# Cross-attention on one core: the logarithm of each softmax sum is fed back as rows of the scores matmul

## The chip, the core and the metric

One core of a Trainium2 chip runs the whole program. The metric is the device time of one execution in microseconds (us); lower is better. The kernel is written engine by engine: each engine has its own list of instructions in a fixed order, and semaphores make one wait for another.

## What is computed

```python
q = split_heads(x @ w_q)                 # x: 4 batches x 2048 tokens x 640; 20 heads of 32
k, v = split_heads(text @ w_k), split_heads(text @ w_v)            # text: 120 tokens x 1024
k_ip, v_ip = split_heads(ip @ w_k_ip), split_heads(ip @ w_v_ip)    # ip: the last 8 tokens
out_text = softmax(q @ k.T / sqrt(32)) @ v
out_ip   = softmax(q @ k_ip.T / sqrt(32) + mask) @ v_ip
out = (out_text + out_ip) @ w_out + b_out + x
```

The mask depends on the token's place in a 64 x 32 grid and on four boxes per batch: the first four of the 8 keys ("dummy") are masked by -10000 where the token is in some box, the other four, one per box, where it is not in that box. There are thus two softmaxes per head and token, over 120 keys and over 8 keys, and their results are added. All is float32; matmuls that need full precision are made of two halves, `hi` (rounded to the matmul's fast float32 form, fp32r) and `lo` (the remainder), as three products.

## The kernel before

**Tiles and units.** The 8192 tokens are cut into 16 tiles `t` of 512 tokens, and the 640 features into 5 groups `g` of 128 features, which are 4 heads `j`. A unit is one (t, g): 80 in all. A first block (`keys_and_values`) computes keys, values and the mask and stores keys and values in device memory; the second (`attention`) runs the units as a software pipeline written out by hand. At step (t, g) the engines work on unit (t, g) and on units one to four steps older (`earlier(t, g, lag)`), in the order of the calls in each engine's `iteration`.

**One unit before, on TensorE (PE).** `project` makes q, 15 matmuls of 128 x 512 in five thirds. `bound` (lag 1, L637 to L639) computes the scores with tokens on partitions, four times for 128 tokens each: q as weights, a block-diagonal `kb` with all four heads' 128 keys as moving data, one matmul of 512 columns and two of 32 for the 8 ip keys. `score` (lag 3, L654) computes the text scores again with keys on partitions: weights `kst` (97 rows: three times 32 key rows, and a row of ones), moving `stack` (q_hi, q_lo, q_hi, and a row with minus the maximum of each token). `values` (L668, L671) multiplies the exponents `probs` by v, and by `ones`, which puts the softmax sums into `l_bank`. `ip_values` (lag 4, L680) adds the ip part, `turn` (L696) transposes four blocks of per-token results, and once per tile, at g = 3, `output` makes the last projection of the tile before: 5 groups of 15 matmuls of 512 columns.

**The other engines before.** VectorE (DVE) reads each quarter of `bound`: the maximum over the text keys (L918) and the ip scores with scale and mask (L922); then it normalizes (`scale_values`, three operations, `add_ip`, one, of 512 columns each). ScalarE (ACT) takes the exponents of the transposed scores (`exps`, L820, two of 1024 columns per unit), copies roundings (`q_high`, `att_high`, `x_high`, `copy_rows`), takes the reciprocal of the sums by a logarithm and an exponent (L853, L855) and the ip exponents (L861). GpSimd (POOL) makes the low halves of x and att and the normalized ip probabilities. SyncE's queue (SP) issues every DMA in program order: three of q into `stack` per unit (L551), the row of maxima (L566), loads of x, stores of the output, and new keys and values at each batch.

PE's order in a step, the two middle thirds of it left out:

```python
score(*s, 0); project(*now, 0); project(*now, 1); bound(*a, 0); bound(*a, 1)
...
values(*s); turn(t, g)
```

Of the kernel before, what the change touches and what calls it, by code (L numbers as in the profile page):

```python
# [7 lines left out]
F32 = mybir.dt.float32  # L27
F32R = mybir.dt.float32r
ALU = mybir.AluOpType
# [3 lines left out]
P = 128  # L33
# [3 lines left out]
BOXES = 4  # L37
# [9 lines left out]
STACK = 3 * DH + 1  # L47
IPROWS = 3 * J * IP
TURNED = IPROWS + J
GRID_W, GRID_H = 64, 32  # L50
assert GRID_W * GRID_H == S
# [14 lines left out]
def xattn_kernel(nc, xT, ctxT, boxes, gx, gy, ident, wq, wk, wv, wkip, wvip, wo, bo, outT):  # L66
# [5 lines left out]
    v_d = scratch("v_d", (B, TEXT, D), F32)  # L72
    vip_hi_d = scratch("vip_hi_d", (B, IP, D), F32)
    vip_lo_d = scratch("vip_lo_d", (B, IP, D), F32)

    with ExitStack() as ctx:
# [3 lines left out]
        def sem(name):  # L80
# [8 lines left out]
        mask = sb("mask", [P, TILES * RT, IP])  # L89

        x_sb = sb("x_sb", [P, 2 * G * W])

        kb = sb("kb", [P, G, J * KEYS], F32R)
        kb_lo = sb("kb_lo", [P, G, J * IP], F32R)
        kb_cleared = sem("kb_cleared")
        v_stored = sem("v_stored")
        x_loaded = [sem(f"x_loaded{k}") for k in range(G)]

        keys_and_values(nc, ctx, sb, sem, xT, x_sb, x_loaded, kb, kb_lo, kb_cleared, v_stored, ctxT, boxes, gx, gy, ident, wq, wk, wv, wkip, wvip, wo, bo,
                        wq_hi, wq_lo, wo_hi, wo_lo, bias, idn, mask,  # L100
                        kt_hi_d, kt_lo_d, v_d, vip_hi_d, vip_lo_d)
        attention(nc, ctx, sb, sem, xT, x_sb, x_loaded, kb, kb_lo, kb_cleared, v_stored, outT, wq_hi, wq_lo, wo_hi, wo_lo, bias, idn, mask,
                  kt_hi_d, kt_lo_d, v_d, vip_hi_d, vip_lo_d)


def keys_and_values(nc, ctx, sb, sem, xT, x_sb, x_loaded, kb, kb_lo, kb_cleared, v_stored, ctxT, boxes, gx, gy, ident, wq, wk, wv, wkip, wvip, wo, bo,
                    wq_hi, wq_lo, wo_hi, wo_lo, bias, idn, mask,
                    kt_hi_d, kt_lo_d, v_d, vip_hi_d, vip_lo_d):
# [3 lines left out]
    V_FILLS = 2 * B  # L112
    G_LEFT = (G + 1) // 2
    IP_PARTS = (slice(0, G_LEFT * P), slice(G_LEFT * P, D))
    assert B * D <= G * W
    with ExitStack() as temp:
# [8 lines left out]
        v_sb = x_sb[0:TEXT, G * W:G * W + B * D].rearrange("p (b n) -> p b n", b=B)  # L125
# [40 lines left out]
        with nc.Block() as block:  # L166
            @block.sync
            def _(sp):
# [34 lines left out]
                for b in range(B):  # L203
                    sp.wait_ge(value_read, 2 * (b + 1))
                    sp.dma_start(v_d[b, :, :], v_sb[:, b, :]).then_inc(v_stored, 16)
# [911 lines left out]
```

## Time and profile before

| | |
|---|---|
| median of 3 runs | 1102.23 us (1102.11 to 1102.68) |
| profiled execution, span from the first to the last instruction | 1100.3 us |
| PE busy, share of the span | 98% |
| DVE | 61% |
| ACT | 42% |
| POOL | 31% |
| DMA queue q1, share of 16 engines | 61.3% |
| mean granted TensorE clock | 0.993 of full |

The profiled execution's span is 1.9 us below the median of the runs; a sum made against the span is compared with the runs by adding that. In timelines, the duration of a PE record is that of one matmul from its dispatch to its end; matmuls follow each other faster than that, so the cost of a matmul is read from the start of one to the start of the next.

### The profile page before, as it was taken

Reading aid. Unit: us, or ns where it says so; the run is one execution under the profiler, and the core shown is the slowest. Engines: PE = TensorE matmul, PEld = TensorE weight load, DVE = VectorE, ACT = ScalarE, POOL = GpSimd, SP = SyncE. Lnnn points to the kernel's source line nnn. Section 1 sums busy time; section 2 is a strip of 40 time slices with the busy share of each in tenths; the row PEclk is TensorE's granted clock in tenths of the full one; section 3 lists DMA queues with packets and bytes.
Section 4 is the critical chain, followed back from the end, with each engine's and each line's share of the span. In section 5 each row is a group of like instructions: output and inputs, shape, how many; then the busy total and the mean of one; then the engine's idle time right before and its main releaser. Section 6 shows DMA issues by size and latency. Waiting matters only on the chain.

```text
span 1100.3 us, 19480 instructions
## 1 busy us (share of the span) xinstructions
PE 1073.3 (98%) x5643; PEld 768.2 (70%) x5643; DVE 669.9 (61%) x1516; ACT 459.1 (42%) x744; POOL 337.6 (31%) x483
## 2 busy tenths in 40 slices
PE   8997999999999999999999999999999999999997
PEld 3555677777767777777767777677767777677765
DVE  1525684848576584848576584838567584848563
ACT  0232452526254452526254452526254452526242
POOL 0000432415152432415152432415152332515121
PEclk9998999999999999999999999999999999999999
DMA  9749654665659654665659664665659664665521
GB/s 350 276 149 132 121 88 125 96 140 81 125 94 128 145 87 124 94 139 82 125 93 129 145 88 124 92 139 82 123 96 129 145 89 124 89 143 80 101 49 48
DMA packets 84042, 132.30 MB, mean 120 GB/s; under 512 B 22072, under 2 KB 24888, under 8 KB 83768
## 3 DMA queue, kind: packets, MB, share of 16 engines
q1 hardware_dynamic: 84024, 132.09, 61.3%
q8 instruction: 8, 0.13, 0.1%
q14 instruction: 10, 0.08, 0.0%
HBM read 43.49 MB, written 24.99 MB: 62 GB/s over the span
## 4 chain that ended last, share of the span: by engine, by line
PE 84%; SPq 3%; DMA 3%; DVE 1%; issue 1%; ACT 1%; ACTq 0%; DVEq 0%
PE q_bank L615 9%; PE q_bank L616 8%; PE q_bank L617 8%; PE a_bank L637 7%; PE pv_bank L668 7%; PE s_bank L654 6%; PE l_bank L671 6%; PE t_bank L715 5%; PE t_bank L717 5%; PE t_bank L716 5%; PE t_bank L696 4%; PE q_bank L717 3%; PE q_bank L715 3%; PE q_bank L716 3%; PE a_bank L639 3%; DMA stack<-by_row 2%
## 5 line engine op out<-in xcount | busy, mean ns | idle before, releaser
L918 DVE TENSOR_REDUCE by_query<-a_bank 128x4 f32<-128x480 f32 x320 | 208.2, 651 | 26.9 <-PE a_bank L639 26.7
L820 ACT ACTIVATE probs<-s_bank 120x1024 f32<-120x1024 f32 x160 | 163.3, 1021 | 124.5 <-PE s_bank L654 124.5
L853 ACT ACTIVATE rough<-l_bank 128x512 f32<-128x512 f32 x80 | 47.8, 598 | 350.7 <-PE l_bank L671 350.6
L615 PE MATMUL q_bank<-x_lo,wq_hi 128*128 128x512 f32 x395 | 171.0, 433 | 2.8 <-DVE x_lo L1009 2.8
L616 PE MATMUL q_bank<-x_hi,wq_lo 128*128 128x512 f32 x395 | 157.2, 398 | 0.0
L617 PE MATMUL q_bank<-x_hi,wq_hi 128*128 128x512 f32 x395 | 156.3, 396 | 0.0
L1033 POOL TENSOR_TENSOR by_query<-ip_n,one 128x128 fp32r<-128x128 f32 x80 | 32.6, 408 | 350.5 <-PE t_bank L696 350.5
L637 PE MATMUL a_bank<-kb,q_hi 128*128 128x512 f32 x320 | 132.7, 421 | 1.2 <-DVE ip_s L922 0.8
L1040 POOL TENSOR_TENSOR att_lo<-att,att_hi 128x512 fp32r<-128x512 f32 x80 | 102.7, 1284 | 72.7 <-ACT att_hi L835 72.7
L941 DVE TENSOR_TENSOR att<-l_bank,rough 128x512 f32<-128x512 f32 x80 | 55.4, 692 | 104.8 <-ACT rough L855 104.8
L654 PE MATMUL s_bank<-stack,kst 97*120 97x512 f32 x320 | 107.6, 417 | 8.9 <-DMA stack<-by_row 7.7
L1046 POOL TENSOR_TENSOR x_lo<-x_sb,x_hi 128x512 fp32r<-128x512 f32 x75 | 102.6, 1384 | 36.3 <-ACT x_hi L871 36.3
L980 DVE SCALAR_TENSOR_TENSOR out_sb<-t_bank,bias,x_sb 128x512 f32<-128x512 f32 x46 | 34.5, 751 | 109.4 <-PE t_bank L717 109.4
L1022 POOL TENSOR_TENSOR ip_n<-ip_e,ip_rec 128x128 f32<-128x128 f32 x80 | 32.7, 408 | 206.3 <-DVE ip_rec L934 206.3
L715 PE MATMUL t_bank<-att_lo,wo_hi 128*128 128x512 f32 x225 | 90.4, 402 | 0.0
L717 PE MATMUL t_bank<-att_hi,wo_hi 128*128 128x512 f32 x225 | 89.3, 397 | 0.0
L716 PE MATMUL t_bank<-att_hi,wo_lo 128*128 128x512 f32 x225 | 89.1, 396 | 0.0
L615 PEld LDWEIGHTS q_bank<-x_lo,wq_hi 128*128 128x128 f32 x395 | 75.1, 190 | 17.9 <-issue 3.6
L617 PEld LDWEIGHTS q_bank<-x_hi,wq_hi 128*128 128x128 f32 x395 | 74.6, 189 | 17.6
L668 PE MATMUL pv_bank<-probs,v_now 120*32 120x512 f32 x640 | 85.5, 606 | 0.6 <-DVE att L952 0.6
L639 PE MATMUL a_bank<-kb,q_lo 128*128 128x32 f32 x320 | 84.4, 264 | 0.0
L671 PE MATMUL l_bank<-probs,ones 120*32 120x512 f32 x640 | 83.3, 592 | 0.0
(121 smaller groups left out, 1892.0 us busy)
## 6 DMA issues: line engine op xcount, KB each, us to landing
stack<-q_hi SPq DMA_DIRECT2D x160, 256.0 KB, 5.9
x_sb<-xT SPq DMA_DIRECT2D x80, 256.0 KB, 2.8
stack<-q_lo SPq DMA_DIRECT2D x80, 256.0 KB, 5.1
outT<-out_sb SPq DMA_DIRECT2D x80, 256.0 KB, 2.0
w_a<-wk SPq DMA_DIRECT2D x8, 320.0 KB, 6.2
w_c<-wv SPq DMA_DIRECT2D x1, 2560.0 KB, 13.9
w_b<-wkip SPq DMA_DIRECT2D x1, 2560.0 KB, 17.3
w_a<-wvip SPq DMA_DIRECT2D x1, 2560.0 KB, 9.2
```

Of the source, the lines that this page charges most:

```text
L615: nc.tensor.matmul(bank[:, :], wq_hi[:, k, cols], x_lo[:, k, :], start=k == 0, stop=False)
L616: nc.tensor.matmul(bank[:, :], wq_lo[:, k, cols], x_hi[:, k, :], start=False, stop=False)
L617: last = nc.tensor.matmul(bank[:, :], wq_hi[:, k, cols], x_hi[:, k, :], start=False, stop=k == G - 1)
L637: nc.tensor.matmul(bank[:, :], q_hi[:, g % 2, rows], kb[:, g, :], start=True, stop=False)
L654: last = nc.tensor.matmul(s_bank[0:TEXT, i, :], kst[:, j, g, :], stack[0:STACK, g, j, :], start=True, stop=True)
L668: nc.tensor.matmul(pv_bank[j * DH:(j + 1) * DH, :], v_sb[:, h * DH:(h + 1) * DH], probs[:, j, :], start=True, stop=True)
L671: last = nc.tensor.matmul(l_bank[j * DH:(j + 1) * DH, :], ones[:, :], probs[:, j, :], start=True, stop=True)
L715: nc.tensor.matmul(bank[:, :], wo_hi[:, k, cols], att_lo[:, k, :], start=k == 0, stop=False)
L716: nc.tensor.matmul(bank[:, :], wo_lo[:, k, cols], att_hi[:, k, :], start=False, stop=False)
L717: last = nc.tensor.matmul(bank[:, :], wo_hi[:, k, cols], att_hi[:, k, :], start=False, stop=k == G - 1)
L820: nc.scalar.activation(probs[:, 2 * pair:2 * pair + 2, :], s_bank[0:TEXT, :, :], ACT.Exp, scale=SCALE).then_inc(exp_done, 1)
L918: nc.vector.tensor_reduce(by_query[:, rt, IPROWS:TURNED], scores[:, :, 0:TEXT], AX_X, ALU.max, negate=True)
```

## The change

The scores that were computed for the bound are now computed for the sum as well. For each quarter of 128 tokens (`rt`) and each of the four heads one matmul of 128 columns makes the exact masked scores of all 128 keys (`lse_scores`; the weights are the `stack` rows of those tokens, the moving data are `kst`). VectorE takes minus the maximum, ScalarE takes the exponent in place in PSUM, head by head, with the maximum as a per-partition bias and the sum over the 120 text keys accumulated by the same instruction (`exps_and_sums`). The sums of the 8 ip exponents are folded on GpSimd. The logarithm of both sums is made of the exponent bits (VectorE) and the logarithm of the mantissa (ScalarE), and `shift` = minus maximum minus logarithm, as hi and lo, is transposed and written into four more rows of `stack`; `kst` has matching rows of coefficients, and five rows that place the masks. The exponent of `score` is then the normalized probability of all 128 keys, text and ip. `values` has no sums to make, `ip_values`, the block-diagonal keys, the reciprocal and the normalization are gone, and the attention result is read straight from `pv_bank`.

Also changed: the scale is in the keys (made in the first block); the masks are rows in device memory, loaded into `stack`; x is loaded a second time (`res`) for the residual; `x_high` is on VectorE and `att_low` too; the score stage has lag 4, and the output projection is spread, one group of 15 matmuls in each step (`out_unit`), over the steps that follow.

```diff
-STACK = 3 * DH + 1
+MASKS = 1 + BOXES
+SHIFTS = 4
+SCORED = 3 * DH + MASKS
+STACK = SCORED + SHIFTS
...
+KST_DMAS, Q_DMAS = 3, 4
...
-            def bound(t, g, rt):
+            def lse_scores(t, g, rt):
...
-                nc.tensor.matmul(bank[:, :], q_hi[:, g % 2, rows], kb[:, g, :], start=True, stop=False)
-                nc.tensor.matmul(bank_ip, q_hi[:, g % 2, rows], kb_lo[:, g, :], start=False, stop=False)
-                nc.tensor.matmul(bank_ip, q_lo[:, g % 2, rows], kb_ip,
-                                 start=False, stop=True).then_inc(bound_mm, 1)
+                if rt == 0:
+                    pe.wait_ge(q_stacked[g], Q_DMAS * 16 * (t + 1))
+                    pe.wait_ge(kst_loaded[g], KST_DMAS * 16 * batches(t))
+                wait(pe, summed_exp, RT * u + rt - 1)
+                for j in range(J):
+                    last = nc.tensor.matmul(l_bank[rt % 2][:, j * KEYS:(j + 1) * KEYS],
+                                            stack[0:SCORED, g, j, rt * P:(rt + 1) * P], kst[0:SCORED, j, g, :],
+                                            start=True, stop=True)
+                last.then_inc(lse_mm, 1)
...
                 for j in range(J):
                     h = J * g + j
-                    nc.tensor.matmul(pv_bank[j * DH:(j + 1) * DH, :], v_sb[:, h * DH:(h + 1) * DH],
-                                     probs[:, j, :], start=True, stop=True)
-                for j in range(J):
-                    last = nc.tensor.matmul(l_bank[j * DH:(j + 1) * DH, :], ones[:, :], probs[:, j, :],
-                                            start=True, stop=True)
+                    last = nc.tensor.matmul(pv_bank[j * DH:(j + 1) * DH, :], v_now[:, h * DH:(h + 1) * DH],
+                                            probs[:, j, :], start=True, stop=True)
...
-            def ip_values(t, g):
...
-                for rt in range(RT):
-                    last = nc.tensor.transpose(t_bank[0:TURNED, rt * P:(rt + 1) * P], by_query[:, rt, :],
-                                               idn[:, :])
-                last.then_inc(turned, 1)
+                nc.tensor.transpose(t_bank[:, 0:P], by_query[:, :], idn[:, :]).then_inc(turned, 1)
...
+            def exps_and_sums(t, g, rt, q):
+                u = G * t + g
+                act.wait_ge(lse_read, RT * u + rt + 1)
+                for j in range(J):
+                    text = l_bank[rt % 2][:, j * KEYS:j * KEYS + TEXT]
+                    last = nc.scalar.activation(text, text, ACT.Exp, bias=low[:, q, 0, j, rt:rt + 1],
+                                                accum_out=sums[:, q, 0, j, rt:rt + 1])
+                last.then_inc(summed_exp, 1)
...
-                nc.scalar.activation(rough[:, :], l_bank[:, :], ACT.Ln).then_inc(ln_done, 1)
-                act.wait_ge(ln_done, u + 1)
-                nc.scalar.activation(rough[:, :], rough[:, :], ACT.Exp, scale=-1.0).then_inc(rough_done, 1)
...
+                nc.vector.tensor_reduce(low[:, q, 0, :, rt], scores[:, :, 0:TEXT], AX_X, ALU.max, negate=True
+                                        ).then_inc(low_done, 1)
...
+                nc.vector.tensor_scalar(mant[:, :].bitcast(I32), bits, 0x007FFFFF, 0x3F800000,
+                                        ALU.bitwise_and, ALU.bitwise_or).then_inc(mant_done, 2)
...
+                nc.gpsimd.tensor_tensor(shift[:, :], part[:, :], log_m[:, :], ALU.subtract).then_inc(shift_done, 1)
```

**The order on PE.** One ordinary step of the loop before, from the second score pair on (out<-in, columns):

```order
L654 MATMUL s_bank<-stack,kst 120x512 x2
L615 MATMUL q_bank<-x_lo,wq_hi 128x512
L616 MATMUL q_bank<-x_hi,wq_lo 128x512
L617 MATMUL q_bank<-x_hi,wq_hi 128x512
L680 MATMUL l_bank<-by_row,vst 128x512
L637 MATMUL a_bank<-kb,q_hi 128x512
L638 MATMUL a_bank<-kb_lo,q_hi 128x4x8
L639 MATMUL a_bank<-kb,q_lo 128x4x8
```

and its end:

```order
L668 MATMUL pv_bank<-probs,v_now 32x512 x4
L671 MATMUL l_bank<-probs,ones 32x512 x4
L696 MATMUL t_bank<-idn,by_query 100x128 x4
```

The same engine now, from `values` on (L556 is `lse_scores`, L589 `turn`, L601 to L603 `output`):

```order
L580 MATMUL pv_bank<-probs,v_now 32x512 x4
L556 MATMUL l_bank<-kst,stack 128x128 x4
L601 MATMUL o_bank<-att_lo,wo_hi 128x512
L602 MATMUL o_bank<-att_hi,wo_lo 128x512
L603 MATMUL o_bank<-att_hi,wo_hi 128x512
...
L556 MATMUL l_bank<-kst,stack 128x128 x4
L589 MATMUL t_bank<-idn,by_query 128x128
```

The matmuls on `ones`, L680 and three of four transposes are gone, 16 matmuls of 128 columns stand in place of four of 512 and eight of 32, and 15 output matmuls stand in every step.

**The order on ACT now**, one step (L717 `exps`, L726 `exps_and_sums`, L733 ip exponents, L747 `q_high`, L739 `logs`, L752 `att_high`, L759 `copy_rows`):

```order
L717 ACTIVATE probs<-s_bank 128x1024
L726 ACTIVATE l_bank,sums<-l_bank,low 128x120 x4
L733 ACTIVATE ip_e<-ip_s 128x128
L717 ACTIVATE probs<-s_bank 128x1024
L747 ACTIVATE q_hi<-q_bank 128x512
L739 ACTIVATE log_m<-mant 128x32
L726 ACTIVATE l_bank,sums<-l_bank,low 128x120 x4
L752 ACTIVATE att_hi<-pv_bank 128x512
L726 ACTIVATE l_bank,sums<-l_bank,low 128x120 x4
L759 ACTIVATE by_row<-t_bank 64x128
L726 ACTIVATE l_bank,sums<-l_bank,low 128x120 x4
```

Before, this engine had no L726; it had the two reciprocal steps and one `x_high` per unit instead.

**The order on SP now**, one step of a tile that opens a batch (in other tiles without `kst` and `v_now`):

```order
L456 DMA outT<-res 128x512
L463 DMA kst<-kt_hi_d 32x4x128 x2
L463 DMA kst<-kt_lo_d 32x4x128
L470 DMA v_now<-v_d 128x128
L487 DMA stack<-mask_d 5x4x512
L450 DMA res<-xT 128x512
L497 DMA stack<-q_hi 32x4x512 x2
L500 DMA stack<-q_lo 32x4x512
L505 DMA stack<-by_row 4x16x128
```

Before, a step's own transfers were the three of q and the row of maxima. A new one is the second load of x (`res`), and the masks; `lse_scores` waits for the transfers of q and masks, where `bound` read q in place.

## Rows read from the trace of the kernel before

**Rows 1.** The page: busy time by engine; the DMA queue's packets, MB, share.
```profile
PE 1073.3 (98%) x5643; PEld 768.2 (70%) x5643; DVE 669.9 (61%) x1516; ACT 459.1 (42%) x744; POOL 337.6 (31%) x483
...
q1 hardware_dynamic: 84024, 132.09, 61.3%
```

**Rows 2.** Busy time in a stretch as long as one tile in the middle.
```profile
560.00:621.60 61.60, 61.37 (x333) 44.63 (x332) 39.33 (x89) 27.63 (x45) 20.56 (x31) 1.00 0.76 128
```

**Rows 3.** Timeline of PE over one step: start us, duration us, engine, line, instruction.
```profile
564.57 0.71 PE L654 MATMUL s_bank<-stack,kst 97*120 97x512 f32 x2
...
569.14 0.39 PE L617 MATMUL q_bank<-x_hi,wq_hi 128*128 128x512 f32 x1
569.37 0.39 PE L680 MATMUL l_bank<-by_row,vst 96*128 96x512 f32 x1
569.60 0.40 PE L637 MATMUL a_bank<-kb,q_hi 128*128 128x512 f32 x1
569.83 0.18 PE L638 MATMUL a_bank<-kb_lo,q_hi 128*128 128x32 f32 x1
569.86 0.26 PE L639 MATMUL a_bank<-kb,q_lo 128*128 128x32 f32 x1
569.97 0.48 PE L615 MATMUL q_bank<-x_lo,wq_hi 128*128 128x512 f32 x1
570.29 0.40 PE L616 MATMUL q_bank<-x_hi,wq_lo 128*128 128x512 f32 x1
...
571.21 1.07 PE L668 MATMUL pv_bank<-probs,v_now 120*32 120x512 f32 x8
572.09 1.04 PE L671 MATMUL l_bank<-probs,ones 120*32 120x512 f32 x8
573.06 0.64 PE L696 MATMUL t_bank<-idn,by_query 128*100 128x128 f32 x4
573.46 0.71 PE L654 MATMUL s_bank<-stack,kst 97*120 97x512 f32 x2
```

**Rows 4.** Timeline of the weight loads in the same step.
```profile
569.83 0.19 PEld L639 LDWEIGHTS a_bank<-kb,q_lo 128*128 128x128 f32 x1
569.94 0.19 PEld L615 LDWEIGHTS q_bank<-x_lo,wq_hi 128*128 128x128 f32 x1
```

**Rows 5.** Timeline of ACT over the next step.
```profile
574.84 0.30 ACT L861 ACTIVATE ip_e<-ip_x 128x128 f32<-128x128 f32 x1
575.04 1.02 ACT L820 ACTIVATE probs<-s_bank 120x1024 f32<-120x1024 f32 x1
...
579.33 0.63 ACT L835 ACTIVATE att_hi<-att 128x512 fp32r<-128x512 f32 x1 [0.63 <-DVE att L952]
579.86 0.58 ACT L846 ACTIVATE q_hi<-q_bank 128x512 fp32r<-128x512 f32 x1
```

**Rows 6.** Timeline of DVE: the start of one reading of scores to the next.
```profile
567.96 0.65 DVE L918 TENSOR_REDUCE by_query<-a_bank 128x4 f32<-128x480 f32 x1
...
568.62 0.65 DVE L918 TENSOR_REDUCE by_query<-a_bank 128x4 f32<-128x480 f32 x1
```

**Rows 7.** DMA issues: KB each, median us from issue to landing.
```profile
stack<-q_hi SPq DMA_DIRECT2D x160, 256.0 KB, 5.9
...
stack<-q_lo SPq DMA_DIRECT2D x80, 256.0 KB, 5.1
...
v_d<-x_sb SPq DMA_DIRECT2D x4, 300.0 KB, 3.8
```

**Rows 8.** Timeline of SP's queue: an issue of q_lo; the stores of v in the first block.
```profile
72.84 7.87 SPq L205 DMA_DIRECT2D v_d<-x_sb  x4
...
583.35 0.60 SPq L551 DMA_DIRECT2D stack<-q_lo  x1
```

**Rows 9.** Timeline: the first matmul of the units, and the last DVE instruction.
```profile
82.72 0.47 PE L615 MATMUL q_bank<-x_lo,wq_hi 128*128 128x512 f32 x1 [2.84 <-DVE x_lo L1009]
...
1097.07 0.75 DVE L980 SCALAR_TENSOR_TENSOR out_sb<-s_bank,bias,x_sb 128x512 f32<-128x512 f32 x1 [1.38 <-DMA outT<-out_sb]
```

More of the change, by code:

```diff
@@ new lines, in iteration @@
+            def iteration(t, p):
+                for g in range(G):
+                    now, a, b, s = (t, g), earlier(t, g, 1), earlier(t, g, 2), earlier(t, g, 4)
+                    o = out_unit(t, g)
+                    half = p if g < G - 1 else 1 - p
+                    if runs(*s):
+                        score(*s, 0)
+                    for k in range(3):
+                        project(*now, k)
+                    if runs(*s):
+                        score(*s, 1)
+                    if runs(*a):
+                        lse_scores(*a, 0)
+                    for k in range(3, G):
+                        project(*now, k)
+                    if runs(*s):
+                        values(*s)
+                    if runs(*a):
+                        lse_scores(*a, 1)
+                    if runs(*o):
+                        output(*o, half, range(3))
+                    if runs(*a):
+                        lse_scores(*a, 2)
+                    if runs(*b):
+                        turn(*b)
+                    if runs(*o):
+                        output(*o, half, range(3, G))
+                    if runs(*a):
+                        lse_scores(*a, 3)
@@ L881, in iteration @@
                     if runs(*s):
                         exps(*s, 1)
+                    if runs(*now):
+                        q_high(*now, q)
+                    if runs(*b):
+                        logs(*b)
+                    if runs(*a):
+                        exps_and_sums(*a, 0, 1 - q)
+                    if runs(*s):
+                        att_high(*s, p if g == G - 1 else 1 - p)
+                    if runs(*a):
+                        exps_and_sums(*a, 1, 1 - q)
+                    if runs(*b):
+                        copy_rows(*b)
@@ L883, in iteration @@
                     if split:
-                        x_high(t + 1, 1)
-                    if runs(*c):
-                        att_high(*c)
+                        for k in range(3):
+                            x_high(t + 1, k)
+                    if runs(*a):
+                        read_scores(*a, 0, 1 - q)
                     if split:
-                        x_high(t + 1, 2)
                         x_high(t + 1, 3)
-                    if runs(*now):
-                        q_high(*now)
+                    if runs(*b):
+                        exponents(*b, q)
@@ L1007, in _ @@
+                        read_scores(*a, 2, 1 - q)
+                    if not ending and runs(*o):
+                        finish(*o, o_bank)
             for k in range(G):
```

979 lines of the change are left out of this document (434 added, 545 removed).

## The prediction
> **What bounds the kernel now.** I read the page's first part first: PE is busy for 98% of the span, DVE for 61%, ACT for 42% [rows 1]. A busy PE need not be a bound one, so I looked at a stretch as long as a tile: of 61.60 us PE is busy for 61.37, and it holds 333 matmul records where a tile has 335 [rows 2]. The starts in PE's timeline then give a step without output, 573.46 - 564.57 = 8.89 us, and a 512-column matmul, start to start, 0.233 us (569.14, 569.37, 569.60) [rows 3]. A tile is five steps and 75 output matmuls, 5 x 8.89 + 75 x 0.233 = 61.9 us, which agrees with the stretch. So PE never waits in the middle, and the time is PE's list: 61.9 / 5 = 12.38 us per unit. What leaves that list leaves the time, as long as nothing else needs 12 us per unit.
>
> **The change on PE, per unit.**
> - Removed: the four `bound` groups. From L637's start to the second matmul behind it is 570.29 - 569.60 = 0.69; two 512-column ones are 0.466; so the 512-column matmul and its two small ones cost 0.69 - 0.233 = 0.457, four 1.83 [rows 3].
> - Removed: `ip_values`, 0.23; the four matmuls on `ones`, 573.06 - 572.09 = 0.97; three of four transposes, 0.75 of 573.46 - 573.06 = 0.30 [rows 3]. The sum removed is 3.33.
> - Added: 16 matmuls of 128 columns, each with weights of its own. No row shows one. Four transposes, which also stream 128 columns against new weights, take 0.40, so 0.10 each [rows 3]; and where matmuls are short, weight loads of 128 columns start 0.11 apart (569.83, 569.94) [rows 4]. From below, 128 columns at the rate of the 512-column row are 0.06; from above, they take as long as a 512-column one, 0.233. I take 0.11, since the two 32-column matmuls cost just that (0.457 - 0.233 = 0.224 for two), and their record is 0.18 against 0.39 for 512 columns: 480 columns fewer save 0.21, which is full rate for the fast float form even in a short one [rows 3]. 16 x 0.11 = 1.76; bounds 1.0 and 3.73.
> - `project`, `score`, `values` on v and output keep their matmuls; that output is spread costs PE nothing.
>
> PE per unit: 12.38 - 3.33 + 1.76 = 10.81 us.
>
> A rule to weigh here: the Trainium skill's TensorE: Matmul & The Clock Gate, Back-to-back issue gap, gives about 81 ns per matmul of 128 columns with its weight load in a sustained stream. By it the 16 would cost 1.30 and the unit 10.35. This trace's 0.11 between loads of 4-byte weights speaks against it here, and the sum goes by the row.
>
> **ACT, per unit.** It overlaps its instructions: the ip exponents of 0.30 us start 0.20 before the next (574.84, 575.04), `att_high` of 0.63 starts 0.53 before `q_high` [rows 5], so each holds the engine 0.10 less than its record. Without the sums ACT has 2 x 0.92 + 0.20 (ip) + 0.48 + 0.53 (roundings) and two small ones, which I take at the ip row's 0.20: 3.45. Then come 16 exponents of 120 columns with a bias from memory and an accumulated sum. No row has either. From below, each is the 0.20 of the ip exponents (128 columns); from above, it is two instructions of 0.30 without overlap, 0.60. I take 0.40, the middle. 16 x 0.40 + 3.45 = 9.85: under PE's 10.81, where ACT had idle time before.
>
> A rule that speaks against this change: the Trainium skill's VectorE: DVE Perf Modes, Two Vector instructions with no wait between them, says of the Vector engine that an operation that also writes out its accumulator is two instructions. If that holds for ScalarE too, the sums move toward my upper end; no row here shows it.
>
> **DVE and POOL.** DVE reads a quarter every 0.66 us [rows 6], as now. It gives up four 512-column operations of normalization and takes two such (`x_high`, `att_low`) and five small ones; I cost that at nothing, because PE covers it: 61% of 12.38 is 7.6 us per unit, and should stay near that. POOL loses `att_low` and gets seven small ones on its 31% [rows 1]; nothing.
>
> **The wait that is added.** `bound` had q at once; `lse_scores` needs it through DMA. From the last project matmul: 0.2 to ACT's start (a guess) + 0.58 `q_high` [rows 5] + two issues of 0.65 before q_lo's own [rows 8] + 5.1 landing [rows 7] + 0.44 for the first four matmuls + 1.4 for the six project matmuls behind them = 9.0 us until the next unit's q can follow. This loop is shorter than 10.81, so it is hidden in the middle; if that cover goes, the unit takes the loop's length. It does show in the first units, where PE has less to do.
>
> Queued behind the wait are PE's project thirds, and q for the next unit with them. SP itself has seven issues per step, 7 x 0.65 = 4.6 us, and up to 12 at g = 1, 7.8 us; the three q transfers come last among these, before the row transfer that waits for ACT. So at g = 1 of a batch's first tile q is about 1 us late: 4 times, ignored. The second load of x and the masks raise the bytes per unit from 5 x 256 KB = 1.28 MB to about 1.61 MB, in less time, on queues with a share of 61% [rows 1].
>
> **The sum.** Start: 82.7 [rows 9]. The first block now waits for the stores of v, which were waited for later: the last issues end at 72.84 + 7.87 = 80.7, landing 3.8 behind [rows 7, 8], so +3.5, and the coefficients must be in `kst`, +1.5: 87.7. Filling: unit 0 is 4.5, units 1 to 5 go by the loop, 5 x 9.0, together 49.5. Middle: 74 units of T. Drain: four scores and values (2 us each), the last quarters (2) and nine output groups of 15 x 0.233 = 3.5: 41.5, and about 7 for the last five results, whose DVE operations start up to 1097.07 [rows 9] before. That is 185.7 + 74 T.
>
> With T = 10.81: 985.6. Three engines in lockstep, with two banks for the quarters (the third `lse_scores` waits for the exponents of the first), won't meet without gaps: I add 0.3, so T = 11.1 and the span 1007; the median stood 1.9 above the profiled span, so **1009 us**, 8.5% less than now.
>
> **Rivals.**
> 1. *ACT becomes the bound (ends slower).* Place: `exps_and_sums`. T = 3.45 + 16 a. It decides from a = 0.46, and the kernel is slower than before once T exceeds (1100.3 - 185.7) / 74 = 12.36, that is a = 0.56. At 0.50, T = 11.45 and the time 1035; at 0.60, T = 13.05 and 1153. For it: two features that no row has. Against it: half of ACT's span is idle and the ends of the bound are far apart.
> 2. *The 128-column matmuls run at a quarter of the rate (ends slower).* 0.22 each instead of 0.11: T = 10.81 + 1.76 = 12.57, span 1116, median 1118; at 0.233, 1133. The same point of 12.36 is reached at 0.207. For it: L668's float32 matmuls do take several passes, 0.88 for four side by side. Against it: the 32-column record above.
> 3. *The q loop becomes the bound.* With a landing L, T = 3.9 + L; it decides from L = 7.2, and L = 7.9 gives T = 11.8, 1061. For it: more bytes on queues at 61%. Against it: 2 us of slack.
> 4. *The removed matmuls were hidden anyway.* Excluded: PE had no gap to hide them in [rows 2].
>
> **How the numbers follow.** Forecast, T from 10.8 to 11.5: 0.55. Rival 3: 0.13. Rival 1 with a between 0.46 and 0.56, faster still: 0.10; above it, 0.06. Rival 2: 0.12. Better than PE's list by a cheaper matmul: 0.04. About 0.2% is what a measurement of this kernel can tell from no change. Slower: 0.06 + 0.12 = 0.18; within 0.2%: 0.02; faster: 0.80. The low end is T = 10.8 with a fill 2.5 us shorter than I have it, 985. The high end takes in rivals 3, 1's faster half, and 2 at 0.22: 1120. Left out are 1 above that, 2 at its end, and the 0.04 below. The likeliest sign's own range is 985 to 1061.
>
> **What would show it.** After: one step of PE of 11 us by its starts; L556 records 0.11 apart; ACT busy 75 to 90%, the accumulated exponents starting about 0.4 us apart; PE's idle time before L556 small and put down to DMA only in the first six units; DVE under 75%. Wrong if the exponents start 0.5 or more apart (rival 1; the chain of waits then runs through ACT), if four L556 take 0.85 us (rival 2), or if PE waits in the middle for stack<-q_lo (rival 3).

## The result

The changed kernel takes 1068.48 us (median of 4 runs, 1067.21 to 1071.29) against 1102.45 for the kernel before in the same series: a ratio of 0.9692, with a 95% interval of 0.9674 to 0.9709. It is 3.1% faster, where the forecast was 1009 us, 8.5% faster. The sign was right and the time lies inside the range given, but of the 93 us of gain that were forecast only 34 came. The profiled execution has a span of 1065.4 us, 3.1 us under the median.

### The profile page after: what moved, and what is told of

Its sections match the earlier page's. It is cut to its first block and busy times, and to the rows that moved or that the text cites. A ratio compares the mean times of both kernels' runs of the same rounds, so it can differ in the third digit from the quotient of the medians.

```text
span 1065.4 us, 19551 instructions
## 1 busy us (share of the span) xinstructions
PE 997.0 (94%) x4995; PEld 728.3 (68%) x4995; DVE 544.6 (51%) x1390; ACT 761.7 (71%) x3149; POOL 256.4 (24%) x641
## 5 line engine op out<-in xcount | busy, mean ns | idle before, releaser
L726 ACT ACTIVATE l_bank<-l_bank,low 128x120 f32<-128x120 f32 x1280 | 430.4, 341 | 25.7 <-DVE ip_s L813 24.1
L809 DVE TENSOR_REDUCE low<-l_bank 128x4 f32<-128x480 f32 x320 | 210.0, 656 | 262.2 <-PE l_bank L556 261.6
L556 PEld LDWEIGHTS l_bank<-kst,stack 101*128 101x128 f32 x1280 | 186.9, 195 | 131.0 <-issue 80.2
L726 ACT ACTIVATION_READ_ACCUMULATOR l_bank<-l_bank,low 128x1 f32 x1280 | 274.8, 215 | 0.0
L556 PE MATMUL l_bank<-kst,stack 101*128 101x128 f32 x1280 | 196.2, 277 | 31.4 <-DMA stack<-q_lo 16.7
L717 ACT ACTIVATE probs<-s_bank 128x1024 f32<-128x1024 f32 x160 | 164.3, 1027 | 50.6 <-PE s_bank L568 33.9
L601 PE MATMUL o_bank<-att_lo,wo_hi 128*128 128x512 f32 x370 | 156.1, 422 | 1.3 <-DVE res L853 1.3
L603 PE MATMUL o_bank<-att_hi,wo_hi 128*128 128x512 f32 x370 | 145.8, 394 | 0.0
L602 PE MATMUL o_bank<-att_hi,wo_lo 128*128 128x512 f32 x370 | 145.6, 394 | 0.0
L568 PE MATMUL s_bank<-stack,kst 105*128 105x512 f32 x320 | 108.6, 421 | 10.9 <-ACT probs L717 10.9
L747 ACT ACTIVATE q_hi<-q_bank 128x512 fp32r<-128x512 f32 x78 | 46.6, 597 | 89.3 <-PE q_bank L541 89.3
L603 PEld LDWEIGHTS o_bank<-att_hi,wo_hi 128*128 128x128 f32 x370 | 69.3, 187 | 16.6
## 6 DMA issues: line engine op xcount, KB each, us to landing
w_c<-wv SPq DMA_DIRECT2D x1, 2560.0 KB, 13.6
```

Source lines behind the costliest of these rows:

```text
L556: last = nc.tensor.matmul(l_bank[rt % 2][:, j * KEYS:(j + 1) * KEYS], stack[0:SCORED, g, j, rt * P:(rt + 1) * P], kst[0:SCORED, j, g, :], ...
L568: last = nc.tensor.matmul(s_bank[:, i, :], kst[:, j, g, :], stack[:, g, j, :], start=True, stop=True)
L601: nc.tensor.matmul(bank[:, :], wo_hi[:, k, cols], att_lo[:, place, :], start=k == 0, stop=False)
L602: nc.tensor.matmul(bank[:, :], wo_lo[:, k, cols], att_hi[:, place, :], start=False, stop=False)
L603: last = nc.tensor.matmul(bank[:, :], wo_hi[:, k, cols], att_hi[:, place, :], start=False, stop=k == G - 1)
L717: nc.scalar.activation(probs[:, 2 * pair:2 * pair + 2, :], s_bank[:, :, :], ACT.Exp).then_inc(exp_done, 1)
```

## The profile after

The page's busy times, and the DMA queues, the instruction loads among them:

```profile
PE 997.0 (94%) x4995; PEld 728.3 (68%) x4995; DVE 544.6 (51%) x1390; ACT 761.7 (71%) x3149; POOL 256.4 (24%) x641
...
q1 hardware_dynamic: 97411, 157.17, 71.3%
q14 instruction: 62, 0.51, 0.2%
q8 instruction: 17, 0.28, 0.1%
```

Against [rows 1] ACT has gone from 42% to 71% and PE from 98% to 94%: PE now has gaps. Where they are is seen stretch by stretch (stretch in us; then us, PE, weight loads, DVE, ACT and POOL busy with their counts, granted clock, DMA share, GB/s):

```profile
86.00:150.00 64.00, 46.56 (x164) 36.01 (x165) 23.70 (x64) 32.41 (x151) 12.83 (x28) 0.69 0.69 109
...
200.00:300.00 100.00, 100.00 (x541) 74.75 (x539) 58.77 (x155) 84.10 (x353) 28.06 (x72) 1.00 0.77 150
600.00:700.00 100.00, 97.39 (x512) 71.63 (x511) 58.27 (x151) 80.73 (x337) 31.07 (x73) 0.98 0.75 149
```

From 200 to 300 us PE never waits, as in [rows 2]. Before that it is idle for 17 of 64 us at a mean clock of 0.69, and later there are isolated gaps. The undisturbed step itself is what was forecast. PE's timeline from the first score pair of one step to that of the next:

```profile
562.37 0.67 PE L568 MATMUL s_bank<-stack,kst 105*128 105x512 f32 x2
...
565.47 0.66 PE L556 MATMUL l_bank<-kst,stack 101*128 101x128 f32 x4
565.96 0.44 PE L539 MATMUL q_bank<-x_lo,wq_hi 128*128 128x512 f32 x1
...
567.49 1.06 PE L580 MATMUL pv_bank<-probs,v_now 128*32 128x512 f32 x8
568.49 0.66 PE L556 MATMUL l_bank<-kst,stack 101*128 101x128 f32 x4
...
571.53 0.29 PE L589 MATMUL t_bank<-idn,by_query 128*128 128x128 f32 x1
...
573.45 0.67 PE L568 MATMUL s_bank<-stack,kst 105*128 105x512 f32 x2
```

That is 573.45 - 562.37 = 11.08 us for a step; from one `turn` (L589) to the next it is 10.96 to 11.10 in 56 of the 79 intervals, 10.96 most often. The `turn` of unit u stands in step u + 2. Four of the new matmuls (565.47 to 565.96) cost 0.49. ACT in the same step, two of the 16 accumulated exponents:

```profile
568.21 0.33 ACT L726 ACTIVATE l_bank<-l_bank,low 128x120 f32<-128x120 f32 x1
568.46 0.20 ACT L726 ACTIVATION_READ_ACCUMULATOR l_bank<-l_bank,low 128x1 f32 x1
568.55 0.33 ACT L726 ACTIVATE l_bank<-l_bank,low 128x120 f32<-128x120 f32 x1
```

An accumulated exponent is two instructions, and the trace shows both for ScalarE. The Trainium skill (VectorE: DVE Perf Modes, Two Vector instructions with no wait between them) says this of the Vector engine; here it holds for ScalarE. But the second one overlaps, and the next exponent starts 0.34 us after the one before.

The time that was not forecast is in three kinds of gaps, each seen in the timeline. First, the filling of the pipeline. PE waits for q's transfer, then twice for ACT:

```profile
102.08 1.12 PE L556 MATMUL l_bank<-kst,stack 101*128 101x128 f32 x4 [6.81 <-DMA stack<-q_lo]
...
107.92 1.11 PE L556 MATMUL l_bank<-kst,stack 101*128 101x128 f32 x4 [1.31 <-ACT l_bank L726]
109.45 1.12 PE L556 MATMUL l_bank<-kst,stack 101*128 101x128 f32 x4 [0.41 <-ACT l_bank L726]
```

Second, at the steps 20, 30, 40, 50 and 60, where the loop over pairs of tiles (six passes of ten steps) jumps back, ACT sits idle while nothing that the profile shows keeps it, and PE waits for it:

```profile
437.60 1.02 ACT L717 ACTIVATE probs<-s_bank 128x1024 f32<-128x1024 f32 x1 [3.49 <-issue]
...
438.68 0.73 PE L568 MATMUL s_bank<-stack,kst 105*128 105x512 f32 x2 [2.33 <-ACT probs L717]
```

The table of waits has this as

```profile
ACT probs L717 <- issue: 16.7, 5, 3.5
```

(us in total, times, longest). Third, in the second step of a batch's first tile, q is issued late, behind the loads of keys, values and the next tile's x, and the next step's first quarter waits for it. ACT's rounding of q, then the queue, then PE:

```profile
334.86 0.60 ACT L747 ACTIVATE q_hi<-q_bank 128x512 fp32r<-128x512 f32 x1 [0.97 <-PE q_bank L541]
...
333.92 2.65 SPq L444 DMA_DIRECT2D x_sb<-xT  x5
...
337.64 1.25 SPq L497 DMA_DIRECT2D stack<-q_hi  x2
...
338.93 0.61 SPq L500 DMA_DIRECT2D stack<-q_lo  x1
...
347.15 0.66 PE L556 MATMUL l_bank<-kst,stack 101*128 101x128 f32 x4 [3.20 <-DMA stack<-q_lo]
```

The deviation, by place, from the intervals between turns. The forecast span was 1007, the measured one 1065.4, 58.4 more.

| place | forecast | measured | difference |
|---|---|---|---|
| first matmul of the units | 87.7 | 87.5 | 0 |
| filling, to the start of step 6 (first score pair, 157.8) | 49.5 | 70.2 | +21 |
| 74 steps of the middle, without their gaps | 821 | 813 | -9 |
| gaps at the five loop ends (2.3, 4.1, 3.9, 4.1, 2.4 over 10.98) | 0 | 16.9 | +17 |
| gaps behind the three later changes of batch (5.0, 3.7, 3.8) | 0 | 12.5 | +12 |
| other long steps, steps 8 and 9 among them | 0 | 8 | +8 |
| drain | 48.5 | 57.4 | +9 |

## The experiments

All are edits of the changed kernel, measured against the kernel before in the same series; where a difference to the changed kernel is given, it is between medians (1068.5).

The medians hold a part that has nothing to do with the edits. From run to run TensorE's granted clock differs in the filling. In the first of these stretches the changed kernel and the run with ACT's loop written out (`e1b_unroll_act`), which is the same program up to step 10, compare like this:

```profile
131.00:142.00 11.00, 9.61 (x36) 7.41 (x40) 5.70 (x17) 7.67 (x34) 4.30 (x8) 0.69 0.76 102
...
131.00:142.00 11.00, 9.35 (x44) 6.36 (x43) 7.82 (x20) 8.75 (x39) 7.29 (x12) 0.86 0.76 102
```

At the lower of its two levels (1.2 GHz, half) the starts of 512-column matmuls are 0.43 us apart instead of 0.23. So it helps to split each profiled execution at two turns, in step 9 and in step 80, which leaves 71 steps between them (us):

| run | to the turn of step 9 | from there to that of step 80 | rest |
|---|---|---|---|
| the changed kernel | 204.4 | 813.0 | 48.0 |
| loop written out | 199.8 | 795.9 | 48.2 |
| loop written out on ACT | 197.1 | 798.4 | 48.1 |
| five x loads behind q | 204.3 | 842.4 | 47.9 |
| x loads spread, ahead of q | 196.6 | 797.5 | 47.9 |
| x loads spread, behind q | 203.2 | 818.1 | 48.0 |
| the start | 199.8 | 812.6 | 48.0 |
| five slots for the residual | 203.8 | 813.7 | 41.3 |
| all together | 202.0 | 785.7 | 41.3 |

The first column moves by over 7 us with no edit before step 10. Only one execution of each run was profiled.

### The loop written out

```diff
-        iteration(0, 0)
-        iteration(1, 1)
-        with engine.Fori(1, TILES // 2 - 1) as pair:
-            for p in range(2):
-                iteration(pair * 2 + p, p)
-        iteration(TILES - 2, 0)
-        iteration(TILES - 1, 1)
+        for t in range(TILES):
+            iteration(t, t % 2)
```

> The loop over pairs of tiles is written out on PE, ACT, DVE and POOL; every instruction that computes stays, and its order. Theory A (the back edge of the long loop stalls ACT): of the profile after, the steps 20, 30, 40, 50 and 60 lose the 3.5 us in which ACT waits for nothing before its first exponent (16.7 us in 5 waits), and the turns there come 10.98 us apart instead of 13.3 to 15.1; the time falls by 16 to 20 us, to 1048 to 1052. Rival B (these gaps come from DMA traffic that recurs every second tile): ACT may start earlier but the gaps stay, and the time changes by under 4 us.

Measured: 1043.84 us, ratio 0.9474 (0.9431 to 0.9518), 24.6 us less than the changed kernel. The waits of ACT for "issue" are gone, and the turns at the former loop ends are 11.0 to 11.9 apart instead of 13.3 to 15.1. Theory A holds. In the 71 steps the gain is 17.1 us, as forecast; the rest of the 24.6 is in the filling, where this run had 4.5 us less and which the edit doesn't touch. The three gaps at the batches stay (13.9, 15.3 and 15.6 us between turns).

On ACT alone:

> The loop is written out on ACT alone; PE, DVE and POOL keep it. If the stall is ACT's alone, this gives all of the gain of writing out every engine's loop (16 to 20 us). If PE, whose body is the longest, stalls behind it as well, half or less of it comes.

Measured: 1050.84 us, ratio 0.9539 (0.9512 to 0.9566), 17.6 less. The intervals at the former loop ends are 11.0, 11.1, 11.2, 11.1 and 11.1 us, so writing out ACT's loop alone removes all five gaps. The two medians are 7 us apart with runs that spread over 9, and the two profiled executions 0.5; no part of the difference stands at the loop ends.

What holds ACT up is to be seen in the trace's record of instruction loads. In the changed kernel, one or two packets of 8 KB on q14 start 0.6 to 0.7 us after ACT goes idle, at each of the five jumps (at 434.81, for instance, in the idle time from 434.11 to 437.60). They take 0.9 to 1.0 us, and ACT starts 1.6 to 1.9 us behind their end. The timing says that ACT's instructions are fetched at the jump and that it waits for them, though the records don't name the engine a load is for. The number of loads by itself costs nothing: the changed kernel has 79 packets and 0.79 MB against 18 and 0.21 before, and with the loop written out there are 101 and 1.15 MB, and no such wait. How the length of the body decides whether there is a fetch, no run here was made to test; a hint stands below, in the run with the new matmuls twice.

### The x loads behind q

```diff
-                    if g == 1 and runs(t, 0) and has_next(t):
-                        for k in range(G):
-                            load_x(t + 1, k)
...
                             sp.dma_start(stack[DH:2 * DH, g, :, :].bitcast(F32), q_lo[:, half, :].bitcast(F32)
                                          ).then_inc(q_stacked[g], 16)
+                    if g == 1 and runs(t, 0) and has_next(t):
+                        for k in range(G):
+                            load_x(t + 1, k)
```

> On the DMA queue the five loads of the next tile's x in the second step of a tile are issued behind the transfers of q instead of ahead of them. Theory A (in the second step of a batch's first tile q is issued late, because 12 issues stand before it): PE's waits of about 3 us before the first quarter's matmuls in steps 22, 42 and 62 go, and with each some time at the lower clock; the time falls by 9 to 13 us, 3 such places at 3.7 to 5.0 each, and by about 1 more at the start. Rival B (q lands late there because keys and values are loaded at the same time, wherever q is issued): the time changes by under 4 us.

Measured: 1093.71 us (median of 10 runs), ratio 0.993 (0.9905 to 0.9954): 25 us slower than the changed kernel. Neither theory has this. The waits of steps 22, 42 and 62 did go (11.0 us between turns), as theory A says, but others came one step later, there and in nearly every ordinary tile (turns 11.8 to 17.8 us apart). In an ordinary tile, the queue, then PE:

```profile
521.03 1.23 SPq L494 DMA_DIRECT2D stack<-q_hi  x2
522.30 0.60 SPq L497 DMA_DIRECT2D stack<-q_lo  x1
523.10 2.70 SPq L444 DMA_DIRECT2D x_sb<-xT  x5
...
533.40 0.61 SPq L497 DMA_DIRECT2D stack<-q_lo  x1
...
542.05 0.66 PE L556 MATMUL l_bank<-kst,stack 101*128 101x128 f32 x4 [1.55 <-DMA stack<-q_lo]
```

The q issued just ahead of the burst is in time: the first quarter of the next step (529.34) doesn't wait. It is the q of the step behind that is late, issued at 533.40 and landed only at 542.05, 8.7 us later. Until shortly before, the DMA engines are full without a pause:

```profile
522.00:532.00 10.00, 10.00 (x55) 7.54 (x54) 5.29 (x15) 8.19 (x35) 1.29 (x5) 1.00 1.04 218
532.00:540.00 8.00, 8.00 (x44) 6.53 (x41) 4.59 (x10) 7.22 (x36) 1.15 (x4) 1.00 1.07 173
```

In the changed kernel the burst (504.72) is issued 4.6 us before that step's q, and the engines are full from 502 to 514 us and at a share of 0.56 from 514 to 520. The x loads suffer as well: their median from issue to landing is 6.9 us here and 4.0 there. Why the same bytes in this order keep the engines full for so much longer is not shown.

### The x loads spread over three steps

```diff
-                    if g == 1 and runs(t, 0) and has_next(t):
-                        for k in range(G):
+                    if runs(t, 0) and has_next(t):
+                        for k in {1: (0, 1), 2: (2, 3), 3: (4,)}.get(g, ()):
                             load_x(t + 1, k)
```

> The five loads of the next tile's x are spread over three steps (two, two, one), each ahead of that step's transfers of q as in the changed kernel. The run that put all five behind q was slower, so theory A is now: the q transfers of a step must not share the DMA engines with a burst of 1.28 MB, neither ahead of them in issue (they are issued late) nor right behind them (they land late). A: the waits in steps 22, 42 and 62 shrink from 3.7 to 5.0 us to under 2, the time falls by 6 to 12 us. Rival B (the keys and values of the new batch, four issues more in each step of that tile, are what makes q late): it falls by under 3 us.

Measured: 1046.99 us, ratio 0.9517 (0.9471 to 0.9562), 21.5 less than the changed kernel. The three gaps behind a change of batch are gone (turns 11.0, 11.3 and 11.5 us apart there, with the keys and values loaded as before). In the second step of that tile q is now issued 1.2 us behind the start of the values matmuls (329.17 in PE's timeline of this run, q_hi at 330.33), where it was 2.9 behind them in the changed kernel (334.75, 337.64), and the next first quarter (338.20) does not wait:

```profile
328.36 0.91 SPq L444 DMA_DIRECT2D x_sb<-xT  x2
...
330.33 1.25 SPq L497 DMA_DIRECT2D stack<-q_hi  x2
...
331.63 0.64 SPq L500 DMA_DIRECT2D stack<-q_lo  x1
```

Rival B falls as the sole cause, but the keys and values have a share: in ordinary tiles, which don't load them, the changed kernel has the same burst of five and no gap (11.0 us). In a step it takes both to make q late.

The 71 steps gain 15.5 us: 11.6 at the batches, inside the forecast of 6 to 12, 3.0 in sum at the loop ends (three of them 13.3 to 13.6 us instead of 14.9 to 15.1, the first one 1.6 longer), the rest in single steps. The other 7.8 us of the profiled execution are in the filling, and they can't be put down to the spreading: the run with ACT's loop written out loads x as the changed kernel does and has the same short filling (197.1 against 196.6). This run's four times spread over 11 us.

Spread in the same way, but behind q in each step:

> The five loads of x are spread over three steps, but each behind its step's transfers of q, where the run e4_spread had them ahead. If the burst of five is what hurts, this is as fast as e4_spread (1047, within 4 us). If the place behind q is what hurts, because one or two loads of 256 KB then share the DMA engines with q's transfers, it lies between the run with five behind q (1094) and e4_spread, near 1060 or above.

Measured: 1067.71 us, ratio 0.9669 (0.9651 to 0.9687), as expected of the place behind q. Of the 47 us between five behind q and five spread ahead of q, the burst makes 26 and the place 21; in the 71 steps alone, without the filling, it is 24 and 21.

### The start

```diff
+                    if isinstance(t, int) and t == 0 and g == 0:
+                        pe.wait_ge(coef_loaded, 16)
...
-            pe.wait_ge(coef_loaded, 16)
...
-            nc.scalar.preload_act_table_set("natural_log_exp_and_others")
```

> PE waits for the coefficient rows only before the first quarter's matmuls, and ACT doesn't load its table a second time at the start of the second block. The first matmul came at 87.5 us; it should come 2.5 to 3.5 us earlier, and since the first units are a chain (project, q to the stack, quarter matmuls), the end comes earlier by the same 2.5 to 3.5 us. If the first quarter's matmuls wait for another transfer instead (keys, masks), the time stays within 1 us.

Measured: 1063.76 us, ratio 0.966 (0.9624 to 0.9697), 4.7 less. Its runs spread over 9 us and overlap with those of the changed kernel, so the size is rough. In the profiles the first matmul of the units comes at 84.65 us instead of 87.50, where the runs that leave the start alone have 86.2 to 87.6; so 1.6 to 2.9 us are the edit's. The first turn, at 117.56 instead of 121.29, shows less: without this edit it lies between 117.9 and 121.3 in the runs whose first steps are those of the changed kernel or differ in the x loads alone.

### Five slots for the residual

```diff
-    res = sb("res", [P, 3, W])
+    res = sb("res", [P, 5, W])
...
             for m in range(2, G):
                 load_res(TILES - 1, m)
-                store(TILES - 1, m - 2)
-            for m in range(G - 2, G):
+            for m in range(G):
                 store(TILES - 1, m)
```

> The residual has five slots instead of three, so that at the end no load of a residual waits for a store. Theory: the drain was 57.4 us where 48.5 was forecast, and the last two results wait for a store and then a load, of 3.3 us and more each; the time falls by 4 to 8 us, all of it behind the last matmul. Rival: the drain is long on PE's side (its own chain of scores, exponents, values and output), and the time stays within 2 us.

Measured: 1061.11 us, ratio 0.9615 (0.9589 to 0.964), 7.4 less. In the changed kernel the last two results wait for a load that had itself waited for a store (DVE's timeline, the idle time before each in brackets):

```profile
1053.86 0.75 DVE L853 SCALAR_TENSOR_TENSOR res<-l_bank,bias,res 128x512 f32<-128x512 f32 x1
1058.46 0.75 DVE L853 SCALAR_TENSOR_TENSOR res<-l_bank,bias,res 128x512 f32<-128x512 f32 x1 [3.85 <-DMA res<-xT]
1062.17 0.75 DVE L853 SCALAR_TENSOR_TENSOR res<-t_bank,bias,res 128x512 f32<-128x512 f32 x1 [2.96 <-DMA res<-xT]
```

With five slots the last starts at

```profile
1055.45 0.75 DVE L852 SCALAR_TENSOR_TENSOR res<-t_bank,bias,res 128x512 f32<-128x512 f32 x1
```

which is 6.7 us earlier, of the 8.9 by which the drain exceeded the forecast.

### Half of the accumulated exponents twice

```diff
                 for j in range(J):
                     text = l_bank[rt % 2][:, j * KEYS:j * KEYS + TEXT]
+                    if rt < 2:
+                        nc.scalar.activation(spare_e[:, rt % 2 * J + j, :], text, ACT.Exp, bias=low[:, q, 0, j, rt:rt + 1],
+                                             accum_out=spare_s[:, rt % 2 * J + j:rt % 2 * J + j + 1])
```

> For the first two of the four quarters each accumulated exponent is issued once more, into spare memory: 8 more per unit, 24 in all, at 0.34 us each. By the sum of ACT's list (3.45 + 24 x 0.34 = 11.6 us per unit) ACT is now the bound by 0.6 us over PE's 10.98, and the time rises by 74 x 0.6 = 46 us. If the engines are bound in lockstep by the quarters (the third quarter's matmuls wait for the first's exponents) it rises by more, up to 74 x 2.7 = 200 us. If ACT's list is not near the bound it rises by under 15 us.

Measured: 1171.53 us, ratio 1.0606 (1.0579 to 1.0634), 103 us more. Most turns are 12.34 us apart, and PE waits for ACT in every step; from its table of waits:

```profile
PE l_bank L558 <- ACT l_bank L731: 115.5, 102, 3.1
```

This is not ACT's list alone, which I summed as 11.6. ACT waits too, once in every step, for the projection of q, and PE for ACT's exponents:

```profile
563.02 0.60 ACT L752 ACTIVATE q_hi<-q_bank 128x512 fp32r<-128x512 f32 x1 [0.81 <-PE q_bank L543]
...
569.75 0.66 PE L558 MATMUL l_bank<-kst,stack 101*128 101x128 f32 x4 [1.01 <-ACT l_bank L731]
```

Without its wait ACT's step is 12.34 - 0.81 = 11.5 us, so the list was summed rightly (3.45 + 24 x 0.34). What binds is a loop through both engines, the lockstep of the second alternative. Taking away 8 x 0.34 = 2.72 leaves 9.6 us as the length of that loop in the changed kernel, an estimate. So 16 exponents could cost 0.34 + 1.4 / 16 = 0.43 us each before it binds; I had put that point at 0.46, from ACT's list alone.

### The new matmuls twice

```diff
-                for j in range(J):
+                for j in (0, 1, 2, 3, 0, 1, 2, 3):
                     last = nc.tensor.matmul(l_bank[rt % 2][:, j * KEYS:(j + 1) * KEYS],
```

> Each of the 16 matmuls of 128 columns per unit is issued twice, with the same result. If one costs what the rows of 32-column matmuls cost (0.11 us), the steps grow from 10.98 to 12.7 and the time by 74 x 1.76 = 130 us, a little less where PE waited anyway. If its price is near that of a 128-column stream (0.06), by 70 us; at a quarter of the rate (0.22) by 260 us.

Measured: 1179.05 us, ratio 1.0684 (1.0657 to 1.071). The turns are 12.76 us apart instead of 10.96, so 16 matmuls cost 1.80 and one costs 0.1125 us. The rival of a quarter of the rate is out. The time rises by 110.6 and not by 74 x 1.80 = 133, because part of the gaps is no longer there when a step is longer: the first change of batch still costs (14.06), the last one nothing (12.76).

One gap is new. At the first loop end PE itself stands idle, with nothing seen that keeps it:

```profile
342.93 1.21 PE L568 MATMUL s_bank<-stack,kst 105*128 105x512 f32 x2 [5.05 <-issue]
```

Two instruction packets of 16 KB on q8 start at 337.8 us, as that idle time begins, and take 2.7 and 2.8 us. In the changed kernel, where PE's body is shorter by 160 matmuls, q8 loads nothing between 307 and 903 us, and PE has no such wait.

### All repairs together, and the filling

> The loop written out, x loads spread, the later wait for the coefficients and no second table load, and five residual slots, together. If the parts add up: 1068 - 22 (loop) - 6 to 12 (spread) - 3 to 5 (start) - 4 to 8 (residual) = 1021 to 1033. The rest above the forecast's 1009 is then the filling of the pipeline.

Measured: 1028.55 us, ratio 0.9309 (0.9277 to 0.9341), the fastest of all, and inside its forecast. It lies 39.9 us below the changed kernel, while the four single gains are 58.2 in sum. Most of what is missing is the filling, where the profiled runs of the single repairs had 0.5 to 7.8 us less than the changed kernel, 17 in sum, and this one has 2.4. In the 71 steps the loop's 17.1 and the spread loads' 15.5 come to 27.3 together: there they overlap by 5, since the spread loads shorten the loop ends too. From 200 to 1000 us PE is busy for 793.9 of 800:

```profile
86.00:150.00 64.00, 47.24 (x174) 36.20 (x172) 22.45 (x65) 31.60 (x148) 13.49 (x30) 0.73 0.69 108
...
200.00:1000.00 800.00, 793.90 (x4255) 600.60 (x4253) 474.85 (x1214) 666.48 (x2799) 228.81 (x572) 1.00 0.80 151
```

What is left above the forecast's 1009 is the filling: from the first matmul (84.11) to step 6 (155.18) it takes 71.1 us, 21.6 more than forecast, at a mean clock of 0.73 up to 150 us. The profiled span, 1028.9, is 21.9 above the forecast's 1007. To see what sets it, the projection was taken out of q's chain in the first tile, on top of this version:

```diff
-                    for k in range(3):
+                    filling = isinstance(t, int) and t == 0
+                    for k in range(G if filling else 3):
                         project(*now, k)
...
+                    if filling:
+                        q_low(*now, q)
                     if runs(*a):
                         read_scores(*a, 0, 1 - q)
...
-                    if runs(*now):
+                    if runs(*now) and not filling:
                         q_low(*now, q)
```

> On top of the run with all repairs (1028.6 us): in the first tile alone PE issues all five thirds of the next projection before the first quarter's matmuls, and VectorE takes q_lo before it reads the first quarter, so that a unit's q doesn't wait until the transfer of the q before it has landed. If the fill is long because of that chain (project, q_hi, q_lo, transfer, quarter matmuls, project), the first five steps shorten from 11.0 to 12.7 us to about 9, and the time falls by 6 to 12 us, to 1017 to 1023. If the fill is bound by the quarters' exponents on ACT, which the order doesn't change, it falls by under 3 us.

Measured: 1031.55 us, ratio 0.9355 (0.934 to 0.9371): no gain. The rival holds. With q out of the chain PE now waits for ACT before the third quarter of each step, and the turn of step 9 comes at the same time (202.1 us for 202.0):

```profile
102.70 1.11 PE L552 MATMUL l_bank<-kst,stack 101*128 101x128 f32 x4 [1.50 <-ACT l_bank L722]
...
114.76 1.12 PE L552 MATMUL l_bank<-kst,stack 101*128 101x128 f32 x4 [2.95 <-ACT l_bank L722]
...
126.00 0.66 PE L552 MATMUL l_bank<-kst,stack 101*128 101x128 f32 x4 [2.94 <-ACT l_bank L722]
```

## Why the prediction was right in sign and wrong in size

**Bound and list of PE: right.** The steps in the middle take 10.98 us; forecast 10.81 for the list and 11.1 with gaps. PE is never idle in such a step (busy for 11.00 of 11.00 us from 562 to 573), so the list itself is 0.17 longer than its sum and the 0.3 for gaps is not there: two small errors that partly cancel. The new matmul was priced at 0.11 and costs 0.1125. The Trainium skill's 81 ns for a matmul of 128 columns with its weight load (TensorE: Matmul & The Clock Gate, Back-to-back issue gap) would have given 1.30 for the 16, an estimate, against 1.80 measured; the row decided rightly.

**ACT: right in outcome.** Priced at 0.40 per accumulated exponent, it is 0.34. The read of the accumulator is a second instruction, and takes 0.09 of engine time ahead of the next exponent (568.46 to 568.55), not the 0.30 of the upper end. The rule of the Trainium skill that spoke against the change (VectorE: DVE Perf Modes, the same section) held in its form and not in the price feared. ACT's list is 3.45 + 16 x 0.34 = 8.9 us, the loop through ACT and PE near 9.6 (an estimate), and PE's step 10.98, so neither binds in the middle. Rival 1 did not come true; doubling half of the exponents made the loop bind, at 12.34.

**DVE and POOL at nothing: right.** DVE's share fell to 51%.

**The start: right in its number, in part by luck.** The first matmul comes at 87.5 where 87.7 was forecast. But of that sum the +3.5 for the stores of v does not follow from its rows: 80.7 + 3.8 is 84.5, which is 1.8 behind 82.7. What PE waits for in the trace is the transfer of the coefficients (`[7.46 <-DMA kst<-coef_r]`).

**"Units 1 to 5 go by the loop, 5 x 9.0": wrong, the largest error (+21 us).** The first quarters of the first steps start at 102.08, 114.84, 127.51 and 139.65, 12.1 to 12.8 us apart and not 9.0. The wait for q was real at the first of them, 6.8 us, where q_lo landed 6.9 us after its issue (95.16) and not 5.1; behind that it is under 1 us. I left out that in the first steps the third and fourth quarters wait for the exponents of the first and second with no output matmuls between them, and that PE, idle for 17 of 64 us, runs this stretch at a mean clock of 0.69. How much goes with the clock: in the two runs where it was 0.78 and 0.79 (ACT's loop written out, x loads spread) the turns of the first tile are 10.9 to 11.3 us apart and the filling takes 66.4 us instead of 70.2. So some 4 us go with the clock and 17 are there even so. Freeing q from the loop gave nothing, since PE then waited for the exponents; what would shorten this stretch stays open, and so does why the clock differs from run to run.

**"4 times, ignored": wrong (+12).** The late q at a change of batch was seen and called 1 us. It is 3.7 to 5.0 us at each of the three later changes, and here rival 3 came true, in three steps: q_hi is issued at 337.64, 2.2 us behind the end of its rounding (ACT L747, 334.86 + 0.60), since the five x loads are issued ahead of it. q_lo, issued at 338.93, has landed only at 347.15, 8.2 us later where I had 5.1; behind that wait PE runs at a lower clock for a while (granted 0.89 in each of the stretches 340 to 350 and 350 to 355, 1.00 before and after). The waits alone are 3.2, 1.9 and 2.1 us, and the other 1.8 us of each gap come behind them.

**No term for the loops' ends: wrong (+17).** The change makes the body of the loop two tiles with many more ACT instructions, and at each of the five jumps ACT waits for instructions. None of the rivals had this. Before, the intervals between turns without output lie between 8.80 and 8.92 us in every pass of the loop of one tile, so nothing there spoke of it.

**The drain (+9).** The residual now has three slots in memory, where x stayed in place before. "About 7 for the last five results" took the old way: two further load times behind two stores are 6.7 of the 8.9.

The sum's formula, 185.7 + 74 T, fails in its constant and in gaps that belong to no step; T itself was forecast 1% too long (11.1 for 10.98), which gave back 9 us of the 67 that those places cost.

## What to carry to other kernels

A step's list on the bound engine, added up from start-to-start times, can be right to 1% and the total still be 6% off: what a rewrite adds outside of the ordinary step (filling, ends of loops, changes of batch, drain) needs its own rows, and a place with a "late by 1 us, ignored" is to be worked out with its transfers. When a value that another engine waits for goes through DMA, keep bursts away from it on both sides, in issue ahead of it and in traffic behind it: here the placing of five loads alone moved the time between 1047 and 1094 us. Look at loop ends when a loop body grows; writing the loop out took 17 of 1068 us off here. And before a difference of a few us between two variants is put down to the edit, look where in the two profiles it stands: here the filling alone moved by 7 us between programs that are the same there.

## What the runs showed of the hardware that was not expected

- At the jump back of a loop whose body is ten steps, ACT did nothing for 3.2 to 3.5 us, at all five jumps, and an instruction load of 8 KB started 0.6 to 0.7 us into each of these waits. With the loop written out on ACT alone the waits are gone. PE, with a body longer by 160 matmuls, stood idle for 5.05 us at one jump, beside two loads of 16 KB.
- An accumulated exponent of 128 x 120 in PSUM with a bias from memory is an ACTIVATE of 0.33 us and a read of the accumulator of 0.20, and the pair occupies ACT for 0.34.
- Loads of 256 KB issued right behind q's transfers cost more than the same loads ahead of them: one or two per step behind q, 1067.7 us and 818.1 for 71 steps; ahead of q, 1047.0 and 797.5. The loads' own median from issue to landing was 6.8 us behind q and 3.6 ahead of it.
- The same instructions got a granted clock of 0.69 in one run and 0.86 in another, from 131 to 142 us. The filling differed by 4 us, and the time to step 9 by 7.
